# Two of sixteen tap products a chunk move from ScalarE to GpSimd

**Profiler page.** The page is one execution under the profiler, slowest core; times in us unless marked ns, Lnnn a source line. Parts: engine busy times, 40 slices in busy tenths (PEclk is TensorE's granted clock), DMA queues, the critical chain, the costliest instruction groups (busy, mean ns, idle before and its releaser), DMA issues. The chain is left out here.

```text
span 1569.3 us, 20529 instructions; the slowest of 8 cores (1557.6 to 1569.3 us)
## 1 busy us (share of the span) xinstructions
PE 1247.8 (80%) x7389; PEld 984.1 (63%) x7389; DVE 1356.7 (86%) x1389; ACT 1118.0 (71%) x1635; POOL 1194.1 (76%) x547
## 2 busy tenths in 40 slices
PE   0008778988899999898899889862779989798997
PEld 0007557766677787676677667641567767697773
DVE  3485599999999999999999999998998998516998
ACT  0104689999989999999999999983244544247874
POOL 0100699999999899999999999796388889327774
PEclk9999899999987889999999999975899999799998
DMA  9761242242232223324223330108657762000012
GB/s 285 237 220 41 94 142 85 71 141 87 90 124 101 97 101 114 114 71 141 88 98 115 101 128 31 58 28 254 211 179 246 232 191 86 0 1 1 36 41 86
DMA packets 97577, 179.15 MB, mean 114 GB/s; under 512 B 7924, under 2 KB 61252, under 8 KB 97348
## 3 DMA queue, kind: packets, MB, share of 16 engines
q1 hardware_dynamic: 89364, 150.47, 28.9%
q0 software_dynamic: 6000, 23.59, 4.6%
q10 hardware_dynamic: 2112, 3.78, 0.8%
HBM read 130.50 MB, written 31.59 MB: 103 GB/s over the span
## 5 line engine op out<-in xcount | busy, mean ns | idle before, releaser
L729 DVE SCALAR_TENSOR_TENSOR banks<-u,taps,banks 128x1024 f32<-128x1024 f32 x624 | 768.3, 1285 | 41.6 <-ACT banks L579 33.1
L683 POOL TENSOR_TENSOR pool_y<-pool_y,product 128x1024 f32<-128x1024 f32 x256 | 612.5, 2395 | 38.9 <-ACT product L579 14.2
L475 PE MATMUL banks<-x_high,wq_high 128*128 128x512 f32 x864 | 372.7, 431 | 0.0
L475 PE MATMUL banks<-x_low,wq_high 128*128 128x512 f32 x864 | 354.7, 411 | 0.0
L475 PE MATMUL banks<-x_high,wq_low 128*128 128x512 f32 x864 | 354.6, 410 | 0.0
L579 ACT ACTIVATE product<-u,taps 128x1024 f32<-128x1024 f32 x304 | 350.7, 1167 | 0.7 <-POOL pool_y L683 0.7
L486 PE MATMUL banks<-identity,y 128*128 128x128 f32 x768 | 128.5, 293 | 92.1 <-ACT qkT L619 76.3
L561 ACT ACTIVATE u<-banks,bias 128x512 f32<-128x512 f32 (+1 forms) x256 | 177.7, 694 | 30.9 <-PE banks L475 30.4
L475 PEld LDWEIGHTS banks<-x_low,wq_high 128*128 128x128 f32 x864 | 171.5, 199 | 40.6
L475 PEld LDWEIGHTS banks<-x_high,wq_high 128*128 128x128 f32 x864 | 172.8, 200 | 37.3 <-ACT lead L554 3.3
L475 PEld LDWEIGHTS banks<-x_high,wq_low 128*128 128x128 f32 x864 | 172.4, 200 | 31.5
(11 more groups left out here) (162 smaller groups left out, 2036.0 us busy)
## 6 DMA issues: line engine op xcount, KB each, us to landing
st_x<-in_x SPq DMA_DIRECT2D x16, 1536.0 KB, 24.4
x<-in_x SPq DMA_DIRECT2D x16, 1536.0 KB, 10.4
a_x<-in_x SPq DMA_DIRECT2D x15, 1536.0 KB, 6.9
x_high<-in_x POOLq DMA_DIRECT2D x15, 1536.0 KB, 6.9
v_scratch<-pool_y SPq DMA_DIRECT2D x32, 512.0 KB, 3.1
p_loaded<-v_scratch SPq DMA_DIRECT2D x16, 1024.0 KB, 6.6
u<-u SPq DMA_DIRECT2D x88, 128.0 KB, 2.2
p_window<-lead_scratch SPq DMA_DIRECT2D x16, 640.0 KB, 7.1
```

Source lines behind the costliest of these rows:

```text
L475: last = nc.tensor.matmul(up[h], w[:, k, columns(t)], xp[:, c % 2, k, h * HALF:(h + 1) * HALF], start=(k == 0 and i == 0), stop=(k == T - ...
L683: nc.gpsimd.tensor_tensor(to, to, product[:, n % PRODUCTS], ALU.add).then_inc(pooled, 1)
L729: nc.vector.scalar_tensor_tensor(image(to), shifted(t, tap), taps[:, t, tap:tap + 1], image(acc[d % 2]), ALU.mult, ALU.add).then_inc(done, 1)
```

**Timings so far.**

| | before |
|---|---|
| time, median of 3 runs | 1574.44 us (1574.05 to 1585.22) |
| time of the profiled execution | 1571.09 us |
| its span on the slowest core | 1569.3 us |
| VectorE busy | 1356.7 us (86%) |
| PE busy | 1247.8 us (80%) |
| GpSimd (POOL) busy | 1194.1 us (76%) |
| ScalarE (ACT) busy | 1118.0 us (71%) |

**Reference program.**

```python
x = x + attention(gn(x))      # layer 0
x = x + fft_ffn(gn(x))        # layer 1

# in attention:
qkv = einsum('bchw,oc->bohw', x, w_qkv)                       # 384 -> 1152 channels
qkv = conv_general_dilated(qkv, w_dw, (1, 1), 'SAME',         # depthwise 3x3
                           feature_group_count=1152)
q, k, v = split(qkv, 3, axis=1)                               # 8 heads of 48 channels
attn = einsum('bhcn,bhdn->bhcd', l2norm(q), l2norm(k)) * temperature
```

**Change tried.** For tile 7 the product of tap index 6, and for tile 8 that of tap index 7, are made by GpSimd with a tensor_scalar (times the tap, plus 0.0) into the same ring, right before the addition that uses it. ScalarE no longer makes those two. They have a semaphore of their own, and the count that the other products are waited for by leaves them out.

```diff
+            MADE_BY_POOL = [(0, 6), (1, 7)]
...
-                          12: [(2, 2, 0)], 13: [(0, 4, 0)], 14: [(0, 5, 0), (0, 6, 0)], 15: [(0, 7, 0)],
+                          12: [(2, 2, 0)], 13: [(0, 4, 0)], 14: [(0, 5, 0)], 15: [(0, 7, 0)],
...
-                          2: [(1, 5, 1)], 3: [(1, 6, 1)], 4: [(1, 7, 1)]}
+                          2: [(1, 5, 1)], 3: [(1, 6, 1)]}
...
+            own_products = sem("a_own_products")
...
+            def made_by_scalar(n):
+
+                c, at = divmod(n, len(ADDED))
+                return c * (len(ADDED) - len(MADE_BY_POOL)) + sum(a not in MADE_BY_POOL for a in ADDED[:at])
...
-                    for i in range(2, 5) if d == 3 else range(5, 8) if d == 4 else ():
+                    for i in range(2, 5) if d == 3 else range(5, 7) if d == 4 else ():
                         pool_product(C - 1, 1, i)
...
+                def make_product(c, e, i):
+
+                    n, tap, t = nth_added(c, e, i), DVE_TAPS[i], POOLED[e]
+                    pool.wait_ge(u_written, c * STEPS + 2 * ORDER.index(t) + 2)
+                    after(pool, pooled, n - PRODUCTS + 1)
+                    nc.gpsimd.tensor_scalar(image(product[:, n % PRODUCTS]), shifted(t, tap), taps[:, t, tap:tap + 1], 0.0,
+                                            ALU.mult, ALU.add).then_inc(own_products, 1)
+
                 def convolve(c, some):
                     for e, i in some:
                         n = nth_added(c, e, i)
+                        if (e, i) in MADE_BY_POOL:
+                            make_product(c, e, i)
...
-                        pool.wait_ge(products, n + 1)
+                        if (e, i) in MADE_BY_POOL:
+                            pool.wait_ge(own_products, c * len(MADE_BY_POOL) + MADE_BY_POOL.index((e, i)) + 1)
+                        else:
+                            pool.wait_ge(products, made_by_scalar(n) + 1)
                         nc.gpsimd.tensor_tensor(to, to, product[:, n % PRODUCTS], ALU.add).then_inc(pooled, 1)
```

**Estimate beforehand.** The prediction took GpSimd and VectorE as both full in stage a, GpSimd then setting the pace: 43 us of products less some 13 us free time, +30 us. It forecast 1606 us, between 1588 and 1638, slower at 0.84.

**Outcome.** Slower: a run takes 1.1% more time than it did.

| | before | after |
|---|---|---|
| median | 1574.24 us (4 runs) | 1592.37 us (4 runs) |
| ratio to before, 95% interval | | 1.0111 (1.0064 to 1.0157) |
| profiled execution, its span | 1571.09, 1569.3 us | 1599.73, 1597.9 us |
| VectorE busy | 1356.7 us (86%) | 1355.5 us (85%) |
| ScalarE busy | 1118.0 us (71%) | 1090.5 us (68%) |

The account below looks back on a forecast made before the run.

Parts of the forecast that it names:

- GpSimd and VectorE are full at once: Stage a: chunk 55.1 us; VectorE's tap steps and gram addition fill 55 us, GpSimd's operations and load issue 53.5 us.
- GpSimd will set the pace: Stage a after the change: GpSimd splits the next chunk's x, and the turned tiles wait for its additions.
- One product costs 1.35 us with its hand-over: GpSimd's new products in stage a: 1.35 us each, 2.7 us a chunk, 43 us in 16 chunks.
- The stretched copy: Lower neighbour for GpSimd's product: its copy of 768 elements at 833 ns, stretched to 1024, 1.1 us; kernel +22 us.
- the two-input addition: Other bound for GpSimd's product in stage a: its addition at 2.40 us; at 2.4 us the kernel loses about 63 us.
- Some 13 us of it fall into GpSimd's free time: Stage a: about 1 us a chunk is free on GpSimd; some 13 us off the 43 leaves +30 us.
- ScalarE's relief comes off no path that ends last: Stage a: ScalarE's 2.3 us a chunk saves nothing; VectorE waited only 5.4 us for it from 300 to 900 us.
- Not slower if the product took 1 us or less and the idle time swallowed it: Stage a: this, plus ScalarE's relief removing VectorE's waits, gives about 1575 us; chances: faster 0.04, within 1% 0.12.

**Why the prediction had the cause right and the size too large.**

The main cause of the measured outcome (1592.37 against 1574.24 us, a ratio of 1.0111 with an interval from 1.0064 to 1.0157): GpSimd, which was nearly full in stage a, got two further operations of 1.27 us a chunk and now sets the length of every chunk. It issues one load of x a chunk, so the spacing of these issues is that length; it was 56.03 us on average before and 57.15 after. With one, two and four products made by GpSimd a chunk took 56.05, 57.15 and 59.5 us and the kernel 1.0004, 1.0111 and 1.0341 of its time before; with nobody making the two products, so that GpSimd added whatever lay in their buffers, the loss was gone (0.9974).

- *GpSimd and VectorE are full at once, and GpSimd will set the pace.* Right. Its load issues, 55.1 to 59.9 us apart before, came 57.1 to 57.2 us apart in each of the 13 chunks between the second issue and the last after, and TensorE and ScalarE waited for its additions (27.4 and 20.1 us in the stretch from 300 to 900 us).
- *One product costs 1.35 us with its hand-over, 43 us in 16 chunks.* Nearly: 1.12 us and 0.15 of hand-over, 1.27, or 41 us. The stretched copy (1.1 us) was the right neighbour, the two-input addition (2.40) was not.
- *Some 13 us of it fall into GpSimd's free time, +30 us remain.* This is the step that failed: the loss was 18 us, so of the 41 us some 23 were absorbed. The price of a product mattered less (43 against 41 us): even at 1.1 us a product the forecast's own sum still gave +22 us. (The sum also makes 1604 us; the 2 us up to the 1606 forecast have no term.) The free time had been read as 1 us a chunk from the stretch between 300 and 900 us, and the ends of the stage were left out. For that stretch the reading holds: its ten chunks from 322 to 879 us took 55.7 us on average, 1.1 more than the 54.6 that GpSimd needed. Before, the 13 chunks between the second and the last load issue took 56.03 us on average; GpSimd, at 57.15 less two products, needed 54.6, which leaves 1.4 us a chunk: of the 33 us that 26 products cost in these 13, 18.5 were absorbed. The first of them, 59.9 us long, lies ahead of that stretch, and it became 57.1. The rest is at the end: the last chunk has no next x to split, and there GpSimd stood still, waiting for VectorE. The first of these waits shrank from 5.81 to 2.79 us (timelines before and after); two later ones stayed at 1.1 us each:

```profile
1011.41 2.41 POOL L683 TENSOR_TENSOR y<-y,product 128x1024 f32<-128x1024 f32 x1 [5.81 <-DVE y L729]
```

```profile
1027.16 2.42 POOL L703 TENSOR_TENSOR y<-y,product 128x1024 f32<-128x1024 f32 x1 [2.79 <-DVE y L749]
```

  From the last load issue to the end of the stage the change cost 1.0 us, for five products of 1.27.
- *ScalarE's relief comes off no path that ends last, as VectorE hardly waited for it.* True of the changed kernel: with ScalarE making the two products as well, the kernel took 1.0121 of before instead of 1.0111, and the intervals overlap widely. Not true by itself: with nobody making them the kernel was 0.26% faster than before (0.10 to 0.42%), and the chunks in which ScalarE also writes the rows at a seam between two cores' quarters became shorter (58.35 us to 55.42 in one, on the same core). The forecast had counted VectorE's waits for ScalarE alone, 5.4 us in the 600 us from 300 to 900; GpSimd's additions waited 5.8 us for it there. The change could not use this, for GpSimd needed 57.15 us in every chunk.
- *Not slower if the product took 1 us or less and the idle time swallowed it.* It took 1.27, and the idle time was enough for one product a chunk but not for two: with one alone the time did not move (1.0004, from 0.9971 to 1.0038).

Left open: why a chunk grows by 1.1 to 1.2 us a product from one to two to four products rather than by the whole 1.27; the means of GpSimd's additions fell with the number of products (those of the turned tiles from 2402 to 2388 to 2377 ns, those of tiles 7 and 8 from 2402 to 2400 to 2395), which over the 22 additions would account for some 0.1 us of a chunk at each step, a part of the difference.

**What to carry to other kernels.**

Work moved to an engine that is nearly full costs what lies above its free time, so count that time over the whole stage, its first and last rounds and its odd long rounds too, and not from a plain round: the spacing of an instruction that the engine issues once a round shows it directly. A first small dose can be free and the second cost nearly its full length, as here, where the first product a chunk cost nothing measurable and the second 18 us in 16 chunks; so a dose of one is worth a run before a dose of two. In this kernel the relief of the engine that gave work away showed (0.26%) only where the other engine was not loaded with that work.

**What the runs showed of the hardware.**

GpSimd's tensor_scalar (128 x 1024 float32, times a number per partition, plus a constant) took 1.12 us in the changed kernel, less than half of its two-input addition of the same size at 2.40 us. The Trainium skill, page GPSIMD Engine Reference, section Engine selection, puts two-input operations on GpSimd at about half VectorE's speed and one-input ones at roughly line rate; the trace agrees with this order, at 1.10 ns an element against 2.34.

VectorE's tap step kept its 1285 ns with the 32 further operations on GpSimd. GpSimd was nearly as full before, so this is no comparison with an idle one. The Trainium skill, page SBUF — State Buffer, section Who interferes with whom, states that a VectorE instruction with at most one input in SBUF, outside the modes that use two ports, does not contend with GpSimd; the step reads one tensor, `u`, from SBUF and its sum from PSUM, and the trace agrees as far as these runs go.
